# A decoder block with a state-space scan, cross-attention and a mixture of experts: the loop written out, decays in PSUM, scores in fp32 from 32-row slices

**Profiler page.** The page is one execution under the profiler, slowest core; times in us unless marked ns, Lnnn a source line. Parts: engine busy times, 40 slices in busy tenths (PEclk is TensorE's granted clock), DMA queues, the critical chain, the costliest instruction groups (busy, mean ns, idle before and its releaser), DMA issues.

```text
span 576.3 us, 4046 instructions
## 1 busy us (share of the span) xinstructions
PE 332.0 (58%) x960; PEld 130.7 (23%) x960; DVE 380.0 (66%) x586; ACT 202.7 (35%) x322; POOL 230.2 (40%) x159
## 2 busy tenths in 40 slices
PE   5420245105756855386666751956938718987785
PEld 0000001002312312243222220422313304432331
DVE  4799992908988766397989482898996415711222
ACT  3640042400225366021353572032533620465423
POOL 3486761801867644023496252063674100110000
PEclk9665575555588887596997966698879866999679
DMA  7643035230320623120211713022200110000000
GB/s 219 286 155 124 22 107 223 59 114 42 117 74 1 234 102 127 47 73 3 108 58 36 291 48 132 2 75 73 75 18 29 36 78 0 3 20 0 0 1 18
DMA packets 10561, 46.53 MB, mean 81 GB/s; under 512 B 2768, under 2 KB 4752, under 8 KB 6032
## 3 DMA queue, kind: packets, MB, share of 16 engines
q1 hardware_dynamic: 10544, 46.34, 21.7%
HBM read 42.76 MB, written 3.38 MB: 80 GB/s over the span
## 4 chain that ended last, share of the span: by engine, by line
PE 28%; DVE 25%; issue 23%; DMA 9%; POOL 8%; ACT 5%; SPq 1%; DVEq 1%; POOLq 0%; ACTq 0%
DVE hst L635 12%; DMA qs<-q_parts 6%; DVE bbar L630 5%; PE psM L902 5%; PE psU L889 4%; PE psS L831 3%; DVE hc L643 3%; POOL hpair L442 2%; PE psH L871 2%; DVE mx L685 2%; PE psU L871 2%; POOL ub L436 2%; PE psG L899 2%; POOL hpair L446 1%; PE psY L792 1%
## 5 line engine op out<-in xcount | busy, mean ns | idle before, releaser
L442 POOL TENSOR_TENSOR hpair<-hc 128x512 f32<-128x512 f32 x32 | 47.0, 1469 | 173.1 <-DVE hc L643 173.1
L436 POOL TENSOR_TENSOR ub<-bcb,xcur 128x512 f32<-128x512 f32 x64 | 99.7, 1574 | 39.1 <-DVE xcur L625 28.2
L635 DVE TENSOR_TENSOR_SCAN hst<-abar,bbar 128x512 f32<-128x512 f32 x64 | 109.2, 1706 | 0.2
L685 DVE TENSOR_REDUCE mx<-psS 128x3 f32<-128x462 f32 (+1 forms) x96 | 53.2, 580 | 62.8 <-PE psS L831 61.5
L831 PE MATMUL psS<-ks,qs 72*128 72x154 bf16 x256 | 39.9, 287 | 91.7 <-issue 39.8
L630 DVE SCALAR_TENSOR_TENSOR bbar<-abar,ub 128x512 f32<-128x512 f32 x64 | 84.6, 1322 | 8.1 <-ACT abar L504 5.9
L533 ACT ACTIVATE pt<-psS 128x512 f32<-128x512 f32 x80 | 47.6, 595 | 82.8 <-PE psS L860 45.0
L792 PE MATMUL psY<-hpair,W 128*128 128x512 f32 x32 | 26.2, 913 | 73.7 <-POOL hpair L446 73.7
L643 DVE SCALAR_TENSOR_TENSOR hc<-hst,rA,bcb 128x512 f32<-128x512 f32 x64 | 58.5, 914 | 0.1
L831 PEld LDWEIGHTS psS<-ks,qs 72*128 72x128 bf16 x256 | 24.9, 118 | 134.0 <-issue 89.3
L563 ACT ACTIVATE gl<-psU,W 128x512 f32<-128x512 f32 x32 | 22.0, 686 | 91.1 <-PE psU L889 90.9
(11 more groups left out here) (133 smaller groups left out, 440.4 us busy)
## 6 DMA issues: line engine op xcount, KB each, us to landing
bcb<-bc_rows SPq DMA_DIRECT2D x32, 1024.0 KB, 4.9
qs<-q_parts SPq DMA_DIRECT2D x12, 384.0 KB
q_parts<-qp SPq DMA_DIRECT2D x12, 128.0 KB, 1.7
ks<-k_parts SPq DMA_DIRECT2D x4, 360.0 KB
W<-in_pack SPq DMA_DIRECT2D x1, 1417.5 KB, 10.0
out_T<-dtall SPq DMA_DIRECT2D x4, 256.0 KB, 2.0
xall<-in_xT SPq DMA_DIRECT2D x1, 768.0 KB, 6.9
k_parts<-kpall SPq DMA_DIRECT2D x4, 120.0 KB, 2.0
```

The lines of the kernel that those rows point to most:

```text
L436: pool.tensor_tensor(ub[:, i % 4, :], bcb[:, k % N_BC, r, :], xcur[:, :], ALU.mult).then_inc(u_done, 1)
L442: pool.tensor_tensor(hpair[:, i % 2, :], hc[:, 2 * i % 4, :], hc[:, (2 * i + 1) % 4, :], ALU.add).then_inc(pair_done, 1)
L635: nc.vector.tensor_tensor_scan(hst[:, i % 2, :], abar[:, i % N_ABAR, :], bbar[:, i % 2, :], 0.0, ALU.mult, ALU.add).then_inc(h_done, 1)
L685: nc.vector.tensor_reduce(mx[:, tile, h0:h1], psS[i % 2][:, 0:(h1 - h0) * MC].rearrange("p (h m) -> p h m", m=MC), AX.X, ALU.max).then_inc ...
```

**Starting point.**

- median of 3 runs: 579.14 us (577.32 to 580.50)
- span of the profiled execution: 576.3 us
- instructions: 4046
- TensorE busy: 332.0 us (58%)
- VectorE busy: 380.0 us (66%)
- ScalarE busy: 202.7 us (35%)
- GpSimd busy: 230.2 us (40%)
- share of the chain that ended last: PE 28%, DVE 25%, issue 23%, DMA 9%, POOL 8%, ACT 5%

**Reference program.**

```python
# x: (4, 512, 128); ctx_768: (4, 154, 96); N = 16 states, 16 heads of 8, 8 experts, top 2
BC = x @ W_in + b_in
Bm, Cm = BC[..., :N], BC[..., N:]
dt = clip(softplus((x @ W_dt1 + b_dt1) @ W_dt2 + b_dt2), 1e-07, 1e6)
tmp = A * dt[..., None]
A_bar = exp(tmp)
B_barX = expm1(tmp) / tmp * dt[..., None] * Bm[:, :, None, :] * x[..., None]
h = scan(h[t] = A_bar[t] * h[t-1] + B_barX[t])          # along the 512 tokens, per state
x = layernorm(x + sum(h * Cm, axis=-1) + D * x)
q = (x @ q_w + q_b) split in 16 heads; k, v = (ctx @ kv_w + kv_b) split likewise
x = layernorm(x + (softmax(q * 8 ** -0.5 @ k.T) @ v) @ proj_w + proj_b)
top_p, top_e = top_k(softmax(x @ router_w), 2)
x = layernorm(x + sum over the two of top_p * (gelu(x @ w_in[e] + b_in[e]) @ w_out[e] + b_out[e]))
```

**Change tried.**

- The loop is gone: four batches are written out, and waits compare with constants. There are two stages instead of three: the state stage of batch b + 1 is interleaved with the attention and the experts of batch b.
- exp(A dt) goes to two PSUM banks instead of eight SBUF buffers; bbar and the scan read it there.
- The product with C moves from VectorE to GpSimd; GpSimd's sums of two and of four go. TensorE adds all 16 states into one bank, with weights that hold 1/A and the subtraction of the mean; x(1 + D), the residuals and the projections come in the same way, with centred weights.
- q and k are kept in fp32, one head of 8 rows in each slice of 32, next to rows for the negative maxima, which TensorE adds into the PSUM bank of q; the three bf16 parts and their way through DRAM go. The rows of B and C still pass through DRAM.
- Maxima are taken over four heads at a time (16 reductions a batch instead of 24). The value product and the sums of exponentials are written by four products onto 32 output columns each.
- Biases of k and v come as a row of ones in the context; the experts' hidden values have eight buffers.

```diff
@@ plan() @@
+S_AT = (14.0, 57.5, 125.0, 192.5)
+S_PACE = (2.7, 4.2, 4.2, 4.2)
+A_AT = (62.0, 129.5, 197.0, 264.5)
+PREP_AT = (0.0, 20.0, 95.0, 162.5)
...
+        pace = S_PACE[b]
+        for n in range(N):
+            t = S_AT[b] + pace * n
+            g = b * N + n
+            if n % 2 == 0:
+                k = g // 2 - N_BC
+                at = PREP_AT[0] + 2 + 0.1 * n if k < 0 else S_AT[k // 8] + S_PACE[k // 8] * (2 * (k % 8) + 1) + 3.4
+                add(at, "sp", "bcast", b, n // 2)
+            add(t - 2.8, "pool", "u", b, n)
+            add(t - 2.0, "act", "a", b, n)
+            add(t, "dve", "bbar", b, n)
+            add(t + 0.7, "dve", "scan", b, n)
+            add(t + 2.0, "pool", "hc", b, n)
+            add(t + 3.4, "pe", "y", b, n)
+        add(S_AT[b] + 2.9, "pe", "yx", b)
+        norm(S_AT[b] + pace * (N - 1) + 4.4, 0, b)
+
+        t = A_AT[b]
+        for j in range(2):
+            add(t - 14 + 3 * j, "pe", "k", b, j)
+            add(t - 13 + 3 * j, "act", "k", b, j)
+            add(t - 8 + 3 * j, "pe", "v", b, j)
+            add(t - 7 + 3 * j, "act", "v", b, j)
+            add(t + 1.9 * j, "pe", "q", b, j)
+            add(t + 1.0 + 1.9 * j, "act", "q", b, j)
+        for i in range(N_MX):
+            add(t + 2.4 + 0.95 * i, "pe", "mx", b, i)
+            add(t + 3.2 + 0.95 * i, "dve", "mx", b, i)
+        t += 2.4 + 0.95 * N_MX
+        for j in range(2):
+            add(t + 1.0 + 2.0 * j, "pe", "qm", b, j)
+            add(t + 2.0 + 2.0 * j, "act", "qm", b, j)
+        t += 3.2
+        for j in range(N_ST):
+            add(t + 0.7 * j, "pe", "st", b, j)
+            add(t + 0.7 * j + 0.9, "act", "p", b, j)
+            if j % 4 == 3:
+                add(t + 0.7 * j + 1.9, "pe", "pv", b, j // 4)
+        t += 0.7 * N_ST + 2.5
+        add(t - 0.8, "pe", "cx1", b)
+        add(t, "act", "rden", b)
+        add(t + 1.5, "dve", "o", b)
...
@@ decoder_block() @@
+        psA, psY, psT, psS, psO = ps("psA", 2), ps("psY"), ps("psT"), ps("psS", 2), ps("psO", 2)
+
+        psXc = [psY[:, 0, :], psS[:, 0, :], psO[:, 0, :]]
...
@@ sync @@
-                        sp.dma_start(ks[0:9 * HD, :, :].rearrange("r h m -> r (h m)"),
-                                     k_dram[bass.ds(b, 1), :, :].rearrange("o (r h) m -> o r (h m)", h=HEADS).partition_broadcast(3)).then_inc(k_stacked, 16)
...
-                        sp.dma_start(qs[rows, :, :].rearrange("r h t -> r (h t)"), src.partition_broadcast(3)).then_inc(q_stacked, 16)
...
-                        sp.dma_start(qs[MAXROW + j:MAXROW + j + 1, half * HH:(half + 1) * HH, :], nmp[j][:, :]).then_inc(m_stacked, 16)
...
@@ gpsimd @@
-                        pool.tensor_tensor(hpair[:, i % 2, :], hc[:, 2 * i % 4, :], hc[:, (2 * i + 1) % 4, :],
-                                           ALU.add).then_inc(pair_done, 1)
-                        if i % 2:
-                            pool.wait_ge(pair_done, nth(p, i, N // 2))
-                            pool.tensor_tensor(hpair[:, 0, :], hpair[:, 0, :], hpair[:, 1, :], ALU.add).then_inc(quad_done, 1)
...
+                elif t == "hc":
+                    pool.wait_ge(h_done, g + 1)
+                    wait_earlier(pool, y_mm, g + 1 - N_HC)
+                    pool.tensor_tensor(hc[:, g % N_HC, :], hst[:, g % N_H, :], bcb[:, k % N_BC, 2 + row, :],
+                                       ALU.mult).then_inc(hc_done, 1)
...
@@ scalar @@
+                elif t == "a":
+                    if i == 0:
+                        act.wait_ge(dt_done, nth(b))
+                    wait_earlier(act, h_done, g - 1)
+                    nc.scalar.activation(psA[:, g % 2, :], dts[:, b % 2, :], ACT.Exp, scale=w("A", at=i, n=1)).then_inc(a_done, 1)
...
+                        act.wait_ge(pv_mm, nth(b, (i - N_PT) // 4, N_PV))
+                    nc.scalar.activation(pt[:, i % N_PT, :], psS[:, i % 2, :], ACT.Exp, scale=SCALE).then_inc(p_done, 1)
...
@@ vector @@
+                        nc.vector.tensor_tensor(yw[:, :, :], centre.unsqueeze(1).to_broadcast([128, N, 128]),
+                                                rA[:, :].unsqueeze(2).to_broadcast([128, N, 128]), ALU.mult).then_inc(yw_set, 1)
...
+                    nc.vector.tensor_tensor(woc[:, :, :], plain, mean_c[:, 0, :].unsqueeze(2).to_broadcast([128, E, D]),
+                                            ALU.subtract).then_inc(centred, 1)
...
+                elif t == "bbar":
+                    dve.wait_ge(u_done, g + 1)
+                    dve.wait_ge(a_done, g + 1)
+                    nc.vector.scalar_tensor_tensor(out=bbar[:, g % 2, :], in0=psA[:, g % 2, :], scalar=-1.0, in1=ub[:, g % N_U, :],
+                                                   op0=ALU.add, op1=ALU.mult).then_inc(bb_done, 1)
+                elif t == "scan":
+                    dve.wait_ge(bb_done, g + 1)
+                    wait_earlier(dve, hc_done, g + 1 - N_H)
+                    nc.vector.tensor_tensor_scan(hst[:, g % N_H, :], psA[:, g % 2, :], bbar[:, g % 2, :], 0.0,
+                                                 ALU.mult, ALU.add).then_inc(h_done, 1)
...
+                    at = mxp[:, tile, ab, 64 * pair:64 * pair + 64].rearrange("p (r c) -> p r c", c=32)[:, :, 16:18]
+                    bank = (psS, psO)[i % 2]
+                    nc.vector.tensor_reduce(at, bank[:, :, 0:2 * MC].rearrange("p k (j m) -> p k j m", m=MC), AX.X, ALU.max,
+                                            negate=True).then_inc(mx_done, 1)
...
@@ tensor @@
+                elif t == "yx":
+                    if b == 0:
+                        pe.wait_ge(xw_set, 1)
+                        pe.wait_ge(yw_set, 1)
+                    wait_earlier(pe, ln_done[0], b)
+                    mm(psY[:, 0, :], xw[:, :], xall[:, b, :], start=True, stop=False)
+                elif t == "y":
+                    pe.wait_ge(hc_done, g + 1)
+                    mm(psY[:, 0, :], yw[:, i, :], hc[:, g % N_HC, :], start=False, stop=(i == N - 1)).then_inc(y_mm, 1)
...
+                    bank = (psS, psO)[i % 2]
+                    for k in range(2):
+                        rows = slice(32 * (2 * pair + k), 32 * (2 * pair + k) + 32)
+                        last = mm(bank[:, k, 0:2 * MC].rearrange("p (j m) -> p j m", m=MC), qz[rows, ab, tile * 128:(tile + 1) * 128],
+                                  km[rows, ab, :, 0:MC], start=True, stop=True)
+                    last.then_inc(sc_mm, 1)
+                elif t == "qm":
+                    pe.wait_ge(mx_done, nth(b, 8 * i + 7, N_MX))
+                    mm(psT[:, 0, :], qw[:, i, :], x1[:, :], start=True, stop=False)
+                    for tile in range(NT):
+                        last = mm(psT[:, 0, tile * 128:(tile + 1) * 128], mxp[:, tile, i, :], ident, start=False, stop=(tile == NT - 1))
+                    last.then_inc(t_full, 1)
+                elif t == "st":
+                    slot, row = st_item(i)
+                    if i == 0:
+                        pe.wait_ge(mx_done, nth(b, N_MX - 1, N_MX))
+                    if i in (0, 8):
+                        pe.wait_ge(t_free, T_USE["qm", b, i // 8])
+                    if i >= 2:
+                        pe.wait_ge(p_done, nth(b, i - 2, N_ST))
+                    rows = slice(32 * row, 32 * row + 32)
+                    if slot is not None:
+                        last = mm(psS[:, i % 2, :], km[rows, slot // 2, slot % 2, 0:128], qz[rows, slot // 2, :], start=True, stop=True)
+                    else:
+                        for s in range(SLOTS):
+                            last = mm(psS[MPAD * s:MPAD * (s + 1), i % 2, :], km[rows, s // 2, s % 2, 128:MK], qz[rows, s // 2, :],
+                                      start=True, stop=True)
+                    last.then_inc(st_mm, 1)
+                elif t == "pv":
+                    pe.wait_ge(p_done, nth(b, 4 * i + 3, N_ST))
+                    if i == 0:
+                        pe.wait_ge(t_free, T_USE["v", b, 1])
+                    first, end = i == 0, i == N_PV - 1
+                    for k, bank in ((0, 0), (1, 1)):
+                        for row in range(RG):
+                            at = slice(MPAD * row, MPAD * (row + 1))
+                            if k:
+                                vals = ones_r[:, :] if end else ones_m[:, i, :]
+                            else:
+                                vals = vr[:, at] if end else vw[:, i * 128 + MPAD * row:i * 128 + MPAD * (row + 1)]
+                            last = mm(psO[at, bank, :], vals, pt[:, (4 * i + row) % N_PT, :], start=first, stop=end)
...
+                    mm(psXc[2], woc[:, i, :], gl[:, i, :], start=False, stop=(i == E - 1)).then_inc(dn_mm, 1)
```

More of the change, by code:

```diff
@@ L89, in plan @@
[L89 to L102, removed]
@@ L103, in plan @@
[L103 to L155, removed]
@@ L158, in plan @@
[L158 to L174, removed]
+    def add(at, engine, name, b, i=0):
+        tasks.append((at, len(tasks), engine, name, b, i))
+    def norm(at, k, b):
```

(130 more changed lines are left out.)

916 lines of the change are left out of this document (364 added, 552 removed).

**Predicted.** Order and waits were taken to bound the old kernel, with TensorE becoming the fullest engine after the change. First stage 66 us, three periods of 97 and a tail of 80 gave 437 us; predicted 435 us, range 375 to 490.

**Effect.** Change in run time: -6.8%.

The changed kernel takes 538.89 us (median of 4 runs, 537.34 to 540.54) against 578.23 us before; the ratio is 0.932 with a 95% interval of 0.929 to 0.936. It is faster, but by 39 us where 144 were forecast.

The account below looks back on a forecast made before the run.

Parts of the forecast that it names:

- VectorE's relief: State stage on VectorE: about 30 us a batch instead of 63; with maxima, gates and router about 60.
- the length of a period: State stage of one batch interleaved with attention and experts of another: 95 to 100 us, TensorE close to full.
- The sizes in that sum: TensorE's work per batch: state products add 12 us, fp32 scores about 13, value products and sums about 10 back.
- The price of the state products: Sum over states on TensorE: a full fp32 product costs 1.14 us; 16 for 4 add 12 us.
- The tail: Attention and experts of the last batch alone, after the last period: 80 to 85 us, against 126 us before.
- The first stage: States before the first period: 20 us until the first state, 16 at about 2.9 us, 66 us.
- the reading that VectorE's long instructions came from SBUF operands beside GpSimd: Scan and bbar: floors 1.20 and 0.65 us, single ones 5.46 us, read as sharing the SBUF port with GpSimd.
- the large relief: Every step loses the 17.8 us stacked q transfer from its chain; VectorE's states need about 30 us a batch, not 63.
- The other side: Periods: 32-row products don't overlap and chain waits hold states up, 145 us each, 611 us total; chance of slower 0.04.

**Why the direction was right and the size wrong.**

**The main cause.** After the change the time of a period is set by the serial chain of attention and experts on TensorE: it makes up 67% of the chain that ended last (28% before), and in the tail, where no states run, it takes 101.2 us by itself. So VectorE's relief bought nothing in the periods: with the sums over the states put back on VectorE and GpSimd, VectorE had 13 us more to do in the second period and TensorE 9 us less, and the period got 2.7 us shorter. The largest single load on that chain is the scores and maxima in fp32 from 32-row slices. With the tiles of q and k in bf16 and nothing else changed the kernel took 461.4 us instead of 538.9, 19 to 21 us less in each of the four passes. Four kernels separate the type from the rows (those over 128 rows leave out the separation of the heads):

| | 32 rows | 128 rows |
|---|---|---|
| fp32 | 538.9 us | 498.6 us |
| bf16 | 461.4 us | 444.8 us |

The type is worth 77.5 us on 32 rows and 53.8 on 128; the rows are worth 40.3 us in fp32 and 16.5 in bf16; both together 94.1. The rows show in the clock. In the maxima of the second batch the granted clock fell to 0.50 and stayed there, with TensorE busy 4.00 of 4.00 us in three of four windows; over 128 rows it held 1.00 in the maxima, and 0.98 in a period once the scores were over 128 rows too. Whether the number of rows makes it fall, or the longer gaps that two quick products side by side leave, no run separates.

**The step that failed: the length of a period.** The prediction added up TensorE's work, 83 us a batch before and 15 more, at the mean clock of before, 0.82, and took the sum, 97 us, for the length of a period. Periods took 124.1, 121.6 and 119.5 us. The mean clock was as assumed, 0.83. In the second period TensorE is busy for 106.7 us and idle for 15: the work was counted 10 us short, and the waits of the serial chain were put at nothing. Of the 100 us by which the kernel missed the sum, 74 are in the three periods, 21 in the tail and 4.5 in the first stage.

**The sizes in that sum.** TensorE's work rose by 27.5 us a batch over the whole run, to 110.5, where 15 were counted. State products added 16.2 us (6.6 to 22.8) where 12 were counted, scores and maxima 16.8 (18.5 to 35.3) where 13 were, the value products gave back 8.1 (22.7 to 14.6) where 10 were, and adding the maxima into q on TensorE, 5.9 us a batch against 1.3 for the old transposes, was left out. On the path the fp32 scores cost 19 to 21 us a pass, by the run in bf16, not 13. Taking their 13 out of the forecast period leaves, as an estimate, 84 us; the kernel with bf16 scores took 100.6. So of the 25 us missing in a period about 17 are not the scores': they are the other work counted short and the idle time.

**The price of the state products was no price.** The step counted them at 1.14 us each on the path. With 12 of 16 cut to 2 columns (three quarters of the sum over the states left out) the kernel took 539.4 us, the same as with all: in the second period their work fell by 11 us, and the granted clock fell from 0.83 to 0.75, so that the rest took that much longer. Where the maxima and scores ran over 128 rows and the clock stayed up, the same cut took the kernel from 498.6 to 493.0 us. So these 12 products are worth 6 us there; otherwise they fill gaps of the chain.

**The tail failed, by a misreading.** The prediction took the old tail of 126 us for attention and experts of the last batch alone and forecast 80 to 85 us, without a working. The old tail held the experts of two batches (32 records of their first product, 16 in a period). The new one holds those of one and took 101.2 us. With bf16 scores it took 80.9 us, so the 20 us missing are the same 20 us as in each period. That this number equals the forecast is luck, since the forecast had fp32 scores.

**The first stage was nearly right.** Forecast at 66 us, it took 70.5 (98.5 before). The first scan starts at 18.0 us, where 20 were forecast, and the products with C, from 19.30 to 62.87 us, come every 2.9 us, as forecast; the 6.4 us from the last of them to the layernorm were left out. VectorE needs 30.5 us a batch for bbar and scan, as counted (30). With the decays back in SBUF the kernel took 564.5 us, 25.6 more. In its profile, which is 32.5 us longer, 19.1 of these are in this stage, and its scans there take 34.0 us of VectorE instead of 20.8; in the first period, where GpSimd has less to do, they take 19.5 us in both. That bears out the reading that VectorE's long instructions came from SBUF operands beside GpSimd. In the Trainium skill, "SBUF — State Buffer", section "SBUF: two separate sides", a VectorE instruction with two SBUF inputs and a GpSimd instruction that reads SBUF lock each other out of a shared pair of ports. The trace agrees: with the second SBUF input the longest scan took 2.17 us, with the decays in PSUM 1.23. The longest of before, 5.46 us, did not come back, and stays open.

**Where the large relief went.** VectorE's 150 us and the stacked transfer of 17.8 us a step are gone. The three middle periods are still 13.6 us longer in all (365.2 against 351.6). The first of them went from 109.2 to 124.1 us, since it now holds the experts of a batch that the old tail held; the other two stayed (242.4 to 241.1 us), because TensorE took over as the engine that ends last. The measured gain of 39.4 us is 28.0 in the first stage, and 25.0 in the tail less the 13.6 of the periods. Work that moved from the tail into the first period is thus part of both numbers; how much less the tail would take without that move no run isolates.

**The other side.** The feared case, periods of 145 us because 32-row products don't overlap, did not come: two of them take 0.72 us at full clock, where two over 128 rows start 1.03 us apart. They do overlap. The Trainium skill, "TensorEngine Tiling (Array Packing)", section "Key Properties", has tiles work independently and in parallel; here the gain of two side by side was 1.4 times (1.03 / 0.72), and the lower clock took about that much back, since two then took 1.03 to 1.40 us in the chain.

**What to carry to other kernels.**

Where several stages are interleaved on one core, add up the chain of the stage that is serial, by what its instructions take in a stretch where it runs alone (here the tail), and put the busy time of the engine beside it only as a lower bound. Before moving work to TensorE as cheap, ask at which clock it will run: stretches of 32-row products were granted half the clock here, and removing full products from such a kernel let the clock fall further. Before reading a price off an old stage, count which work is in it: a tail of a pipeline of three stages held two batches' experts. Relief on an engine that doesn't end last shows only in the stage where it does.

**What the runs showed of the hardware.**

- TensorE was granted 0.50 (1.2 GHz) in windows in which it was busy without a gap (4.00 of 4.00 us), in a stretch of 32-row products with state products between them (208 to 224 us); the same count and columns over 128 rows held 1.00 (2.4 GHz). In the Trainium skill, "TensorE: Matmul & The Clock Gate", section "What's actually happening", the gate follows how busy the engine has been. Where the clock fell, this case's rows agree: gaps of 3.75 and 4.77 us stood before 0.50 in the first stage, where from 28 us on every product uses 97 to 128 rows. Where it stayed low they don't: four windows with 15.57 of 16 us busy did not bring it back, so here the measurement decides.
- 32 rows don't always mean the low clock: the last scores, on 32 rows and 32 columns each, four at once and with full products between them, ran at 1.00 (256 to 268 us). Nor do 128 rows always hold it: with bf16 maxima over 128 rows it was 0.66 in a window with TensorE busy for 2.88 of 4 us.
- In bf16 on 32 rows the clock fell in the maxima as well, with 2.7 to 2.9 us of 4 busy, so the fp32 passes aren't needed to lower it.
- Cutting 12 of 16 state products short lowered the clock for what was left: 0.83 to 0.75 in the second period, with the time unchanged at 539 us.
- Two products on neighbouring slices of 32 rows ran partly side by side (0.72 us for two fp32 products of 308 columns, against 1.03 us over 128 rows).
- A scan of 128x512 in fp32 took 1.22 us with its decays in PSUM beside a busy GpSimd, and up to 2.17 us with them in SBUF.
